# An image prologue reordered ahead of a chunked attention kernel

**Profiler page.** The page is one execution under the profiler, slowest core; times in us unless marked ns, Lnnn a source line. Parts: engine busy times, 40 slices in busy tenths (PEclk is TensorE's granted clock), DMA queues, the critical chain, the costliest instruction groups (busy, mean ns, idle before and its releaser), DMA issues.

```text
span 250.6 us, 13782 instructions
## 1 busy us (share of the span) xinstructions
PE 228.1 (91%) x5750; PEld 171.6 (68%) x5750; DVE 187.9 (75%) x847; ACT 163.3 (65%) x474; POOL 165.8 (66%) x311
## 2 busy tenths in 40 slices
PE   3697899999999999999999999999999999998810
PEld 1354576878687777867787786878777677767710
DVE  2566776657879788887888878797888878686791
ACT  2305656677767677776767777676787667675742
POOL 7044322363877887797788778777877877855564
PEclk9999999999999999999999999999999999999995
DMA  4900221112122133212312222231232112111024
GB/s 151 285 12 5 80 66 47 41 51 68 35 68 81 51 83 83 70 55 77 96 52 71 77 70 65 76 82 60 60 89 74 58 45 59 55 42 44 13 56 94
DMA packets 26306, 17.20 MB, mean 69 GB/s; under 512 B 3458, under 2 KB 25602, under 8 KB 26244
## 3 DMA queue, kind: packets, MB, share of 16 engines
q1 hardware_dynamic: 25828, 16.12, 23.1%
q10 hardware_dynamic: 416, 0.20, 0.3%
HBM read 6.47 MB, written 4.72 MB: 45 GB/s over the span
## 4 chain that ended last, share of the span: by engine, by line
PE 83%; ACT 6%; POOL 2%; DVE 2%; DMA 2%; issue 1%; SPq 1%; POOLq 0%; DVEq 0%; ACTq 0%
PE bankVS L361 14%; PE bankN L417 13%; PE bankX L506 8%; PE bankX L513 7%; PE bankVS L472 6%; PE bankST L439 5%; PE bankX L483 4%; PE bankVS L496 4%; PE bankX L537 3%; PE bankVS L366 3%; PE bankN L402 3%; PE bankVS L454 2%; DMA wts<-in_weights 2%; PE bankVS L469 2%; ACT sq L624 2%
## 5 line engine op out<-in xcount | busy, mean ns | idle before, releaser
L620 ACT ACTIVATE A<-bankVS 128x512 f32<-128x512 f32 x72 | 43.0, 598 | 28.5 <-PE bankVS L366 25.7
L1055 POOL TENSOR_TENSOR rn<-ve,minus_half 128x3 f32<-128x3 f32 x24 | 22.6, 943 | 50.3 <-DVE ve L806 50.3
L361 PE MATMUL bankVS<-qbd,k 64*64 64x256 f32 x576 | 45.4, 385 | 0.0
L417 PE MATMUL bankN<-vp,A 64*64 64x17 f32 x2304 | 41.1, 206 | 0.0
L417 PEld LDWEIGHTS bankN<-vp,A 64*64 64x64 f32 x2304 | 39.4, 135 | 2.0
L813 DVE TENSOR_TENSOR S<-bankST,cst 128x136 f32<-128x136 f32 x64 | 18.9, 296 | 20.2 <-PE bankST L439 20.0
L1060 POOL TENSOR_SCALAR xn<-h,rn 128x128 f32<-128x128 f32 x72 | 32.3, 461 | 2.5
L796 DVE BATCH_NORM_STATS2 stat<-h 128x6 f32<-128x128 f32 x144 | 32.1, 277 | 0.1
L1069 POOL TENSOR_TENSOR tt<-oc,scale 128x384 f32<-128x384 f32 x22 | 22.3, 1013 | 14.9 <-ACT oc L667 14.9
L1048 POOL TENSOR_SCALAR y<-h,sc,rn 128x128 f32<-128x128 f32 x59 | 29.2, 508 | 2.1
L1032 POOL TENSOR_TENSOR rr<-ms,minus_half 128x3 f32<-128x3 f32 x24 | 20.5, 854 | 6.8 <-DVE ms L852 6.8
(11 more groups left out here) (133 smaller groups left out, 521.5 us busy)
## 6 DMA issues: line engine op xcount, KB each, us to landing
qbd<-q SPq DMA_DIRECT2D x92, 48.0 KB, 1.9
result<-y SPq DMA_DIRECT2D x46, 96.0 KB, 2.3
h<-in_txt SPq DMA_DIRECT2D x32, 96.0 KB, 2.9
h<-in_txt SPq DMA_DIRECT2D x16, 64.0 KB, 2.8
pix<-in_patches SPq DMA_DIRECT2D x1, 512.0 KB, 7.2
h<-himg SPq DMA_DIRECT2D x7, 64.0 KB, 1.9
pix<-in_patches SPq DMA_DIRECT2D x1, 384.0 KB, 4.6
wts<-in_weights SPq DMA_DIRECT2D x1, 324.0 KB, 5.0
```

Source lines behind the costliest of these rows:

```text
L361: pe.matmul(sc_ps[C * half:C * half + C, hh, :], k[r][ch, x0:x0 + C], qbd[r][ch, :, x0:x0 + C], start=True, stop=False, skip_group_check=True)
L417: mm = pe.matmul(nd_ps[rows_of(half, hh), half, c0:c0 + W1E], A[j][tok, hh, h4, :], vp[r][tok, j, HB * hh + h4, :], start=False, stop=(j = ...
L620: act.activation(A[j][:, :, :, :].rearrange("p b h l -> p b (h l)"), sc_ps, ACT.Relu).then_inc(s_A, 1)
```

**Timings so far.**

- median of three runs: 251.08 us (250.69 to 251.10)
- the profiled execution, its own time: 252.37 us
- its span in the trace: 250.6 us
- granted TensorE clock, mean: 0.986
- TensorE busy: 228.1 us (91%)
- VectorE busy: 187.9 us (75%)
- GpSimd busy: 165.8 us (66%)
- ScalarE busy: 163.3 us (65%)
- chain that ended last: TensorE 83%, ScalarE 6%, GpSimd, VectorE and DMA 2% each

**Reference program.**

```python
def _f_noise(x):
    return jnp.sign(x) * jnp.sqrt(jnp.abs(x))

def _noisy_linear(x, w, b, sw, sb, eps_in, eps_out):
    ei = _f_noise(eps_in)
    eo = _f_noise(eps_out)
    w_n = w + sw * (eo[:, None] * ei[None, :])
    b_n = b + sb * eo
    return x @ w_n.T + b_n
...
g = _noisy_linear(x, W1_w, W1_b, W1_sw, W1_sb, eps_in1, eps_out1)
x_gate = g * jnp.tanh(jax.nn.softplus(g))
x_inner = _noisy_linear(x, W2_w, W2_b, W2_sw, W2_sb, eps_in2, eps_out2)
x = x_gate * x_inner
x = x @ W3_w.T + W3_b
return _pos_encoding(x)
...
q = (jax.nn.elu(q) + 1.0) / math.sqrt(E)
k = jax.nn.elu(k) + 1.0
decay_logits = x @ decay_w.T + decay_b
lambdas = (0.9 + 0.1 * jax.nn.sigmoid(decay_logits)) * PLASTICITY
log_lambda_cum = jnp.clip(jnp.cumsum(log_lambdas, axis=1), -50.0, 50.0)
kv = jnp.einsum('blhe,blhf->blhef', k_decayed, v)
memory_state = jnp.cumsum(kv, axis=1)
k_sum_decayed = jnp.cumsum(k_decayed, axis=1)
num = jnp.einsum('blhe,blhef->blhf', q_decayed, memory_state)
den = jnp.einsum('blhe,blhe->blh', q_decayed, k_sum_decayed)[..., None] + 1e-06
out = (num / den).reshape(Bsz, Lsz, D)
out = out @ out_w.T + out_b
rnorm = jax.lax.rsqrt(jnp.mean(out * out, axis=-1, keepdims=True) + EPS_NORM)
return out * rnorm * norm_scale
...
h = h + attention(layernorm(h))
h = h + ffn(layernorm(h))
```

**Modification.**

`WARM` = 14 products of 128x128 ones are put at the head of TensorE's queue; nobody reads their result. Gate 0 and inner 0 move ahead of the row and column sums, inner 1 behind `make_v(0)`. The two loads of the noisy weights go to ScalarE's queue; on the other queue `eo` comes first and the first pixels ahead of `rows`. `eo` lands inside `cols`, in an order which makes the four copies into `epsv` needless (`epsv` is now a part of `cols`). The wait of Mish is for the first bias alone. VectorE takes the statistics of group 0's text chunks before the image chunk is there, and applies group 0's normalisation in GpSimd's place. The bias of the output is split behind step 0 and copied at the end of step 1, and three small constants are made later.

```diff
@@ -45,11 +45,12 @@
 WTS = {"q": (0, D), "k": (D, D), "vd": (2 * D, VD), "o": (2 * D + VD, D), "w3": (3 * D + VD, D)}
 WTS_N = 4 * D + VD
 QKVD = 2 * D + VD
-COL = {n: i for i, n in enumerate(["b1", "sb1", "eo1", "b2", "sb2", "eo2", "ei1a", "ei1b", "ei2a", "ei2b"])}
+COL = {n: i for i, n in enumerate(["b1", "sb1", "b2", "sb2", "eo1", "eo2", "ei1a", "ei1b", "ei2a", "ei2b"])}
 ROW = {"o": (0, D), "w3": (D, D), "ns": (2 * D, D)}
 ROW_N = QKVD + 3 * D
 
 IMAGE = [(0, 1), (1, 3), (4, 4)]
+WARM = 14
 
 
 def state_copies(T):
...
@@ -226,12 +228,10 @@
                 px = slice(P * p0, P * (p0 + n))
                 sp.dma_start(pix[:, :, px], patches[:, :, px]).then_inc(pix_sem[i], 16)
 
-            sp.dma_start(cols[:], cols_in).then_inc(cols_sem, 16)
-            sp.dma_start(eo[:], eo_in[0:1, :].broadcast_to([P, 2 * D])).then_inc(cols_sem, 16)
+            sp.dma_start(cols[:, len(COL):], eo_in[0:1, :].broadcast_to([P, 2 * D])).then_inc(cols_sem, 16)
+            sp.dma_start(cols[:, 0:len(COL)], cols_in).then_inc(cols_sem, 16)
+            load_pixels(0)
             sp.dma_start(rows[:], rows_in).then_inc(rows_sem, 16)
-            sp.dma_start(w12[:], noisy_w).then_inc(n_sem, 16)
-            sp.dma_start(sw12[:], noisy_sw).then_inc(n_sem, 16)
-            load_pixels(0)
             sp.dma_start(wts[:], wts_in).then_inc(wts_sem, 16)
             sp.dma_start(cst[:], cst_in).then_inc(cst_sem, 16)
 
@@ -323,21 +323,22 @@
                                    start=True, stop=True)
                 mm.then_inc(s_hps, 1)
 
-            pe.wait_ge(s_const, 1)
+            pe.wait_ge(s_ones, 1)
+            for _ in range(WARM):
+                pe.matmul(bankX[:, 0:P], all_ones[:, :], all_ones[:, :], start=True, stop=True)
+            pe.wait_ge(s_noise, 1)
+            image_gate(0)
             pe.wait_ge(rows_sem, 16)
             pe.matmul(bankST[:, 1, 0:3 * D], all_ones[0:2, :], rows[:, 0:3 * D], start=True, stop=True).then_inc(s_rows, 1)
+            pe.wait_ge(s_noise, 2)
+            image_inner(0)
             pe.matmul(sum_ps, all_ones[0:2, :], rows[:, 3 * D:], start=True, stop=False)
             pe.wait_ge(wts_sem, 16)
+            image_h(0)
+            pe.wait_ge(s_const, 1)
             pe.matmul(sum_ps, minus_ones[:, :], wts[:, 0:QKVD], start=False, stop=True).then_inc(s_colsum, 1)
-            pe.wait_ge(s_noise, 1)
-            image_gate(0)
-            pe.wait_ge(s_noise, 2)
-            image_inner(0)
-            image_h(0)
             image_gate(1)
             image_gate(2)
-            image_inner(1)
-            pe.wait_ge(cst_sem, 16)
 
             def scores(g, j):
                 T = TILES * g + j
@@ -537,9 +538,11 @@
                     mm = pe.transpose(xqk_ps[:, P * j:P * j + P], k[g % GROUPS][:, P * j:P * j + P], cst_of["ident"])
                 mm.then_inc(s_ktps, 1)
 
+            pe.wait_ge(cst_sem, 16)
             turn_x(0)
             make_q(0)
             make_v(0)
+            image_inner(1)
             make_k(0)
             pe.wait_ge(s_parts, 2)
             image_inner(2)
@@ -591,8 +594,11 @@
 
         @block.scalar
         def _(act):
+            act.dma_start(sw12[:], noisy_sw).then_inc(n_sem, 16)
+            act.dma_start(w12[:], noisy_w).then_inc(n_sem, 16)
             act.wait_ge(s_root, 1)
             act.activation(roots[:, :], roots[:, :], ACT.Sqrt)
+            act.wait_ge(s_root, 2)
             act.activation(rootn[:, :], rootn[:, :], ACT.Sqrt).then_inc(s_root, 1)
             act.preload_act_table_set("mish")
             def mish(i):
@@ -608,7 +614,7 @@
                     ins = act.activation(bias_o[rw, :], part[i][rw, :], ACT.Copy)
                 ins.then_inc(s_bias, 1)
 
-            act.wait_ge(s_noise, 2)
+            act.wait_ge(s_ib, 1)
             mish(0)
             mish(1)
             mish(2)
@@ -683,7 +689,6 @@
             copy_ktok(0)
             copy_x(1)
             relu_scores(0, 0)
-            output_bias()
 
             for c in STEPS:
                 n, a, e = c + 1, c + 2, c - 2
@@ -714,6 +719,8 @@
                 if 0 <= e:
                     act.wait_ge(s_oc, e + 1)
                     square(e, oc[e % GROUPS], (1, 2)).then_inc(s_osq, 1)
+                if c == 1:
+                    output_bias()
             copy_turned(NEXT_LAST)
             normalise_out(LAST - 4)
             act.wait_ge(s_osq, NEXT_LAST)
@@ -746,16 +753,12 @@
                 ins.then_inc(s_set, 1)
                 dve.wait_ge(s_set, steps[0])
 
-            dve.tensor_copy(epsv[:, 0:1], col["eo1"])
-            dve.tensor_copy(epsv[:, 1:2], col["eo2"])
-            dve.tensor_copy(epsv[:, 2:6], cols[:, COL["ei1a"]:COL["ei1a"] + 4])
-            link(dve.tensor_copy(epsv[:, 6:], eo[:, :]))
-            dve.tensor_scalar(roots[:, :], epsv[:, :], 0.0, None, ALU.max)
-            dve.tensor_scalar(rootn[:, :], epsv[:, :], -1.0, 0.0, ALU.mult, ALU.max).then_inc(s_root, 1)
-
-            dve.wait_ge(s_root, 2)
+            dve.tensor_scalar(roots[:, :], epsv, 0.0, None, ALU.max).then_inc(s_root, 1)
+            dve.tensor_scalar(rootn[:, :], epsv, -1.0, 0.0, ALU.mult, ALU.max).then_inc(s_root, 1)
+            dve.wait_ge(s_root, 3)
             link(dve.tensor_tensor(noise[:, :], roots[:, :], rootn[:, :], ALU.subtract))
             dve.wait_ge(n_sem, 32)
+
             def noisy_weights(layer):
                 eo_row = noise[:, 6 + D * layer:6 + D * layer + D]
                 for kt in range(2):
@@ -766,13 +769,15 @@
                 own = slice(2 * layer, 2 * layer + 2)
                 dve.tensor_tensor(w12[:, own, :], w12[:, own, :], nz12[:, own, :], ALU.add).then_inc(s_noise, 1)
 
+            def image_bias(layer):
+                b = COL["b1"] + 2 * layer
+                return dve.scalar_tensor_tensor(bias12[:, layer:layer + 1], noise[:, layer:layer + 1], cols[:, b + 1:b + 2],
+                                                cols[:, b:b + 1], ALU.mult, ALU.add)
+
             noisy_weights(0)
-            for layer in range(2):
-                bias_cols = cols[:, COL["b1"] + 3 * layer:COL["b1"] + 3 * layer + 2]
-                dve.scalar_tensor_tensor(bias12[:, layer:layer + 1], noise[:, layer:layer + 1], bias_cols[:, 1:2],
-                                         bias_cols[:, 0:1], ALU.mult, ALU.add)
+            image_bias(0).then_inc(s_ib, 1)
             noisy_weights(1)
-
+            link(image_bias(1))
             dve.wait_ge(s_rows, 1)
             dve.wait_ge(cst_sem, 16)
             link(dve.tensor_tensor(pos_b[:, :], cst_of["pos"], row_ps["w3"], ALU.add))
@@ -822,11 +827,13 @@
                 dve.tensor_copy(neg_b[:, :], cst_of["neg"])
                 dve.tensor_scalar(eps_i[:, :], cst_of["ident"], DEN_EPS, None, ALU.mult).then_inc(s_small, 1)
 
-            def split_output_bias():
+            def read_rows():
                 dve.tensor_copy(scale[:, :], row_ps["ns"])
                 dve.tensor_copy(part[0][:, :], row_ps["o"]).then_inc(s_parts, 1)
                 dve.wait_ge(s_parts, 1)
                 dve.tensor_tensor(rest[0][:, :], row_ps["o"], part[0][:, :], ALU.subtract).then_inc(s_parts, 1)
+
+            def split_output_bias():
                 dve.wait_ge(s_parts, 2)
                 dve.tensor_copy(part[1][:, :], rest[0][:, :]).then_inc(s_parts, 1)
                 dve.wait_ge(s_parts, 3)
@@ -835,8 +842,12 @@
                 dve.tensor_copy(part[2][:, :], rest[1][:, :]).then_inc(s_parts, 1)
 
             image_u(0)
+            dve.wait_ge(s_hload[0], loaded(0))
+            for j in (1, 2):
+                dve.bn_stats(stat[0][:, j, :], h[0][:, j, :])
             image_out(0, h[0][:, 0:1, :])
             dve.wait_ge(s_himg, 1)
+            dve.bn_stats(stat[0][:, 0, :], h[0][:, 0, :]).then_inc(s_stat, 1)
 
             def ahead_moments(a):
                 dve.wait_ge(s_hload[a % H_RING], loaded(a))
@@ -924,15 +935,19 @@
                 dve.tensor_tensor(vp[r][:, :, :, 0:E], vs[r][:, :, :].rearrange("p t (h e) -> p t h e", h=H),
                                   vp[r][:, :, :, E:W1E].broadcast_to([P, TILES, H, E]), ALU.mult).then_inc(s_vp, 1)
 
-            ahead_moments(0)
             ahead_spread(0)
             fold_weights()
-            split_output_bias()
-            constants()
+            dve.wait_ge(s_ln, 2)
+            for j in range(TILES):
+                ins = dve.tensor_scalar(xn[0][:, j, :], h[0][:, j, :], rn[0][:, 0, j:j + 1], rn[0][:, 1, j:j + 1],
+                                        ALU.mult, ALU.add)
+            ins.then_inc(s_ln, 1)
+            read_rows()
             dve.wait_ge(s_xTps, 1)
             dve.tensor_scalar(xT[0][:, :], xqk_ps, 1.0, None, ALU.add).then_inc(s_xT, 1)
             ahead_moments(1)
             ahead_spread(1)
+            constants()
             open_q(0)
             dve.wait_ge(s_zero, 1)
             dve.wait_ge(s_q, 1)
@@ -986,6 +1001,8 @@
                     out_spread(LAST - 3)
                 if 0 <= e:
```

(23 more changed lines are left out.)

**Effect.** The kernel now needs 0.65% more time.

The changed kernel took 253.16 us (median; 250.99 to 255.02) against 251.53 us of the kernel before on the same chips (250.69 to 252.52): ratio 1.0065, 95% interval 1.0035 to 1.0095. Two of its ten executions (254.91 and 255.02 us) ran in a slower state and do not count for the ratio. It is slower by some 0.65%, where about 2% faster was forecast. Its profiled execution took 252.74 us, with a span of 250.8; the one of before (252.37, span 250.6) stood 0.8 us over its kernel's median, and that of the change 0.4 under, so the two traces, side by side, show less of the loss than the medians do.

The account below looks back on a forecast made before the run. TensorE's in-order queue was taken to bound the kernel up to group 0's transposes. 5.4 saved there, less 0.8 for inner 1, plus 0.8 for bias copies, less 0.5 gave about 4.9 to 5: 246.1 us, range 244.3 to 248.3.

Parts of the forecast that it names:

- the forecast gain: Whole kernel: 5.4 us saved at group 0's transposes, about 4.9 to 5 us after the other terms.
- Gate 0 no longer waits for the sums: Head of TensorE's queue: gate 0 waits only for its noisy weights, no longer for row and column sums.
- Fillers raise the clock, and gates 1 and 2 run at 2.4 GHz: TensorE before the transposes: 14 fillers at 1.2 to 7 us lift the clock; gate 2 takes about 1.7 us.
- some 4 us of nearly unbroken work: TensorE in the kernel before: work said to precede the clock's rise, which came only in gate 2.
- the one way to end slower: TensorE falls back to the lower level until step 0, giving about 254 us; slower had chance 0.05.
- the doubled 6.6 us of later products: In the slower case, products between 20.07 and 28.7 us take twice as long at the lower level.
- The weights ready 1.3 us earlier: Ahead of gate 0: noisy weights ready about 1.3 us before 8.42, by two copies gone and a second load queue.
- The last pixels as the next limit: Ahead of gate 2: pixels, landed near 13.9, come about 1 us earlier; gate 2 starts near 12.9.
- VectorE's normalisation of group 0: Ahead of the transposes: normalising on VectorE keeps group 0 ahead of gate 2's end.
- the forecast 14.7 for the transposes: Group 0's transposes start near 14.7 us instead of 20.07, 5.4 saved.
- Inner 1 behind `make_v`: 0.8 lost: After the transposes: the moved inner 1 delays make_k by about 0.8 us.
- The bias copies: 0.8 gained, 0.5 paid: Copies (0.93 us, some 0.8 on the path) leave the path; bias work in steps 0 and 1 costs perhaps 0.5.

**Why the prediction was wrong.**

The forecast was 246.1 us, 2% faster; the change made the kernel 0.65% slower (1.0035 to 1.0095). Two steps of the forecast failed above all, both in TensorE's queue ahead of group 0's transposes. Gates 0, 1 and 2 are the gate products of the three parts of the image, inner 0, 1 and 2 the inner products.

The main cause of the loss against the kernel before is the order of that queue. Two products that spread the bias rows had run between 4 and 7 us, when TensorE waited for weights anyway. The change put gate 0 ahead of them, and so put them on the path between gate 0 and gate 1, at 0.84 and 1.56 us. With these two alone put back ahead of gate 0 the ratio went from 1.0065 to 0.9972, about 2.3 us less; without any fillers the same move took it from 1.0126 to 0.9990.

What kept the forecast gain away is the clock, and that is the larger term. The 14 fillers raised it, but it fell again before gates 1 and 2. With 27 fillers in the place of 14, the order left as changed, it stayed up and the ratio was 0.9922, about 3.6 us less. The new order of the loads took a part too: with it alone undone the ratio was 1.0003 (0.9967 to 1.0040), an interval that touches the changed kernel's, so its size is rough. Each of the three alone is worth about the 1.6 us that were lost, or more. A kernel with the clock kept up and one of the other two as well was not run.

**"Gate 0 no longer waits for the sums."** True, and only half of the account. Gate 0 started at 8.57 us where it had started at 10.30 in the chain of waits, a gain of 1.73. But the prediction had row and column sums on the path and counted them as gone from it. Of these only the column sums (1.68 us, held by the weights' landing at 8.58) were on the path; the rows' products filled a wait. And none was gone, all only changed places: from gate 0 to gate 1 it had been 3.05 us (13.35 less 10.30) and became 5.78 (14.35 less 8.57), 2.73 more. The rows' products add 2.40 of this and the column sums 1.31, less 0.98 by a faster gate 0 and inner 0 and by a wait that is now filled. Gate 1 started 1.0 us later than before. The early wait itself was now filled with products nobody reads. At the high clock the same order costs less: with 27 fillers gate 1 started 3.86 us behind gate 0 (9.65 and 13.51 in the timeline).

**Fillers raise the clock, and gates 1 and 2 run at 2.4 GHz.** The first half was right: gate 0 took 0.71 us in the timeline instead of 1.06. Then the granted clock was 0.50 from about 10.8 to 17.6 us; gate 1 took 2.56 us, exactly as before, and gate 2 took 2.12 instead of the forecast 1.7. With 27 fillers gate 1 took 1.45 us in the timeline, where it took 2.77 with 14, and the kernel was faster than the one before (0.9895 to 0.9949). The prediction also took the rise in the kernel before to have come behind some 4 us of nearly unbroken work. An estimate from the lengths there (gate 2 took 2.88 us, and would have taken 3.4 at the low level and 1.7 at the high) puts the rise near 18.3 us, behind 5.7 us of work without a stop.

The prediction had named this fall as the one way to end slower, at 254 us, and gave slower only 0.05. The measured 253.2 is close to that figure, but by luck and not by its path: the clock was back at 17.6, before the transposes, so the doubled 6.6 us of later products never came, and the loss by order came in its place.

The Trainium skill, in "TensorE: Matmul & The Clock Gate", Part 1, says that the throttled state is the default and that sustained activity lifts it, through a monitor that is not tied to the start of a kernel, so that the point of the change varies between runs. The traces agree. The 14 fillers took 4.79 us in the trace of the changed kernel and 5.14 in another whose queue begins in the same way, so the clock rose at different points. It fell at about 10.8 us in the first, and was already down to 0.52 in the window from 8 to 10 us in the other. The times follow it roughly: the eight executions of the changed kernel behind the ratio took 250.99 to 254.30 us, the fastest with the highest mean granted clock, 0.974, and the slowest with 0.963.

**The weights ready 1.3 us earlier.** They were ready at 8.51 instead of 8.42. The four copies taken away did save time: before, the roots started at 5.58 us, 1.0 behind the last load that they need. But the 5 KB of columns now landed 4.7 us after issue instead of 1.6, behind `eo` and beside the 512 KB from ScalarE's queue, and the roots started at 5.88 us. With all loads in the order of before on one queue the roots started at 4.61 and gate 0 at 7.94. "DMA: Bandwidth & Descriptors" of the Trainium skill, section "Issuing engines are not separate DMA queues", says that transfers from any issuing engine run on the same 16 engines and interleave. The trace agrees: from 2 to 4 us the DMA engines were busy for a share of 0.91 where it had been 0.36, and the columns, issued at 1.16, were in at 5.85. How much of the wait comes from the second queue, and how much from the place behind `eo`, no run separates.

**The last pixels as the next limit.** They were not. The DMA share was 0.21 from 12 to 14 us and 0.00 after 14, so all had landed by then; gate 2 started at 16.91, when gate 1 let it. The forecast had VectorE's normalisation of group 0 stay ahead of gate 2's end. That held in the changed kernel (done at about 16.5, the transposes at 19.03), but not with the clock kept up: with 27 fillers it was done at 16.50 as well, and the chain of waits ran through it. With gate 0 at the changed kernel's 8.57 instead of 9.65 that side would have ended near 15.4, an estimate (16.50 less 1.08), so the forecast 14.7 for the transposes was out of reach there too.

**Inner 1 behind `make_v`: 0.8 lost.** The mechanism was right and the size too large. The lead over the kernel before went from 1.04 us at the transposes to 0.65 at step 0, so it cost 0.40. It also saved its 1.29 us ahead of the transposes.

**The bias copies: 0.8 gained, 0.5 paid.** The gain did not come. In the kernel before the copies stood in the chain of waits, in step 0. With them gone from there the lead was 0.65 us ahead of that place and 0.65 behind it; with them alone put back the lag was 0.70 ahead and 0.70 behind. Without the copies the chain of the changed kernel ran through GpSimd's normalisation of a later group, done at 31.36 us, and TensorE went on only then, 0.68 ahead of before. The new place of the copies cost 0.46 us, at the end of step 1, ahead of the copy that `make_q` waits for; with them put back nothing was lost there.

The sum of the trace: 1.73 earlier at gate 0, 2.73 lost to gate 1, 0.76 gained in gate 2, 1.29 by inner 1 gives the 1.04 us of the transposes; less 0.40, 0.46 and 0.47 at the end of the kernel leaves the profiled span about 0.25 us longer. The medians differ by more, 1.6 us, since the profiled execution of before was 0.8 us over its median and that of the change 0.4 under. What the last 0.47 comes from, a stand of 0.64 us of TensorE inside the last group, was not tested.

Against the forecast, the transposes were 4.3 us late (19.03 for 14.7). An estimate of the parts: 1.4 by the weights, ready at 8.51 and not near 7.1, and 3.6 by the clock (1.9 from gate 0 to gate 1, 1.3 in gate 1, 0.4 in gate 2, by the lengths with 27 fillers and those of the forecast); the forecast had about 0.6 of waiting for pixels, which did not come.

**What to carry to other kernels.**

Before a product is moved behind another, look at what it overlapped: work that fills a wait costs nothing, and ahead of the path's next long product it costs all of its time. Filler products pay as far as the raised clock lasts. If it falls before the long products, these gain nothing, so read the lengths of the long products and not only those behind the fillers: here 27 fillers kept the clock up for them, and 14 did not, even when useful products followed the fillers at once. Issue first the loads that the path needs first: the small load of the columns took 3.1 us longer to land once it stood behind one transfer and beside two large ones.

**What the runs showed of the hardware.**

- The clock can fall although TensorE was hardly idle. With the rows' products between the 14 fillers and gate 0, it was busy 3.69 of the 4 us from 4 to 8, and still the granted clock was 0.57 from 8 to 10 us. With the loads in the order of before, TensorE stood for only 1.08 us between the 14 fillers and gate 0, and the granted clock was 0.91 from 8 to 10 us and 0.50 from 10 to 16. So an idle stretch as long as the 2.80 us behind the fillers of the changed kernel is not needed for the fall. With 27 fillers, which leave no such stretch, it did not fall in the one trace taken. What decides it was not isolated.
- The granted clock column starts at 1.00 also where the engine was at the low level: in the kernel before it is 1.00 from 14 to 18 us, while gate 1 took 2.56 us there and a product of the same shape 1.29 later. The lengths of the products decide.
- The columns (5 KB) as first load landed in 1.6 us and `eo` (128 KB) behind them in 3.4; the other way round, with 512 KB beside them from the other queue, the columns took 4.7 and `eo` 3.7: the small load lost most.
